# Residual of the last stage taken from stored transposes, with the layer norm's scale moved into the combine weights

**Profile.** The page is one execution under the profiler, slowest core; times in us unless marked ns, Lnnn a source line. Parts: engine busy times, 40 slices in busy tenths (PEclk is TensorE's granted clock), DMA queues, the critical chain, the costliest instruction groups (busy, mean ns, idle before and its releaser), DMA issues.

```text
span 1211.1 us, 31230 instructions
## 1 busy us (share of the span) xinstructions
PE 1169.9 (97%) x12239; PEld 799.3 (66%) x12239; DVE 488.1 (40%) x1556; ACT 685.7 (57%) x1264; POOL 113.3 (9%) x235
## 2 busy tenths in 40 slices
PE   7899999999999999999999999999999899999996
PEld 4566666766666666666676666667677466666764
DVE  1134433343334333443334333446677222222665
ACT  1465555656565556555565655567889433332576
POOL 1000000000000000000000000000000111110763
PEclk8899999999999999999999999999899899999999
DMA  6111211121111211121112111036794699997786
GB/s 192 40 52 51 97 52 50 50 78 71 50 50 61 88 50 50 50 98 52 50 50 82 67 50 50 24 105 132 227 234 143 264 423 421 421 422 305 231 270 201
DMA packets 56113, 165.02 MB, mean 136 GB/s; under 512 B 7444, under 2 KB 33982, under 8 KB 43902
## 3 DMA queue, kind: packets, MB, share of 16 engines
q1 hardware_dynamic: 38462, 151.53, 36.1%
q10 hardware_dynamic: 17600, 12.78, 3.4%
HBM read 141.83 MB, written 22.46 MB: 136 GB/s over the span
## 4 chain that ended last, share of the span: by engine, by line
PE 84%; ACT 6%; DMA 3%; issue 2%; DVE 2%; ACTq 1%; SPq 1%; POOL 0%; DVEq 0%; POOLq 0%
PE psum L552 13%; PE psum L479 11%; PE psum L568 8%; PE psum L496 6%; PE psum L489 6%; PE psum L796 4%; ACT arena L1045 4%; PE psum L500 4%; PE psum L533 4%; PE psum L607 3%; PE psum L583 3%; PE psum L770 3%; DMA arena<-in_w 2%; PE psum L611 2%; PE psum L538 2%
## 5 line engine op out<-in xcount | busy, mean ns | idle before, releaser
L863 ACT ACTIVATE arena<-psum,arena 98x784 f32<-98x784 f32 x384 | 329.8, 911 | 247.2 <-PE psum L552 246.4
L552 PE MATMUL psum<-arena 32*98 32x196 f32 x3072 | 177.5, 344 | 6.4 <-ACT arena L863 6.4
L1161 DVE TENSOR_TENSOR arena<-psum,arena 98x384 f32<-98x384 f32 x64 | 32.7, 553 | 363.4 <-PE psum L611 363.4
L552 PEld LDWEIGHTS psum<-arena 32*98 32x98 f32 x3072 | 114.8, 159 | 66.3 <-issue 56.7
L479 PE MATMUL psum<-arena 128*128 128x392 f32 x384 | 138.6, 510 | 1.5 <-DVE arena L1144 0.8
L479 PEld LDWEIGHTS psum<-arena 128*128 128x128 f32 x384 | 71.5, 193 | 58.4 <-issue 12.2
L568 PE MATMUL psum<-arena 98*32 98x196 f32 x2048 | 98.4, 332 | 0.0
L1079 POOL COPY arena<-arena 98x8 f32 x32 | 26.8, 836 | 731.4 <-DVE arena L1174 731.4
L1144 DVE TENSOR_SCALAR arena<-psum,arena 64x392 f32<-64x392 f32 x64 | 43.4, 678 | 100.6 <-PE psum L500 100.1
L568 PEld LDWEIGHTS psum<-arena 98*32 98x32 f32 x2048 | 59.9, 109 | 30.6 <-issue 16.2
L496 PE MATMUL psum<-arena 128*128 128x392 f32 x192 | 73.4, 518 | 5.7 <-DVE arena L1136 5.7
(11 more groups left out here) (126 smaller groups left out, 1730.4 us busy)
## 6 DMA issues: line engine op xcount, KB each, us to landing
arena<-in_w SPq DMA_DIRECT2D x64, 1152.0 KB, 15.0
arena<-in_x SPq DMA_DIRECT2D x31, 1176.0 KB, 7.5
arena<-residual_rows SPq DMA_DIRECT2D x64, 294.0 KB
residual_rows<-arena SPq DMA_DIRECT2D x32, 294.0 KB
out<-arena ACTq DMA_DIRECT2D x32, 294.0 KB
slot_outputs<-arena ACTq DMA_DIRECT2D x32, 96.0 KB, 7.4
arena<-slot_outputs SPq DMA_DIRECT2D x64, 48.0 KB, 3.9
arena<-row_factors SPq DMA_DIRECT2D x2, 1225.0 KB, 14.2
```

Of the source, the lines that this page charges most:

```text
L552: last = mm(ps_sc[0:TP, c, t * NTOK:(t + 1) * NTOK], k_s[rows, cols(i, t)], qm[p.par][g][rows, i * NTOK:(i + 1) * NTOK], start=True, stop= ...
L863: fn(dst.rearrange("p a t n -> p a (t n)"), ps_sc[0:TP, strips, 0:TWO], ACT.Sigmoid, bias=abias, scale=float(D) ** -0.5).then_inc(sig_done, 1)
```

**Timings so far.**

| | before |
|---|---|
| time, median of 3 runs | 1210.52 us (1205.78 to 1221.99) |
| time of the profiled execution | 1212.9 us |
| its span | 1211.1 us |
| busy: TensorE, ScalarE, VectorE, GpSimd | 1169.9, 685.7, 488.1, 113.3 us |
| bytes moved by DMA | 165.02 MB |
| stretch 1130 to 1200 us (last stage): TensorE, ScalarE, VectorE busy of 70.00 us | 65.16, 52.27, 47.99 us |
| the same stretch: DMA share, rate | 0.86, 266 GB/s |

**Task.**

```python
h = layernorm(h + attention(h))              # h = (x - mean) / sqrt(var + 1e-5)
xn = rms_norm(h, norm_weight);  tok = l2_normalize(xn)
sl = l2_normalize(slots) * scale[:, None]    # 64 slots
logits = einsum('sd,btd->bst', sl, tok)
dispatch_w, combine_w = softmax(logits, -1), softmax(logits, -2)
y = einsum('btd,bst->bsd', xn, dispatch_w)
y = fc2(gelu(fc1(y)))                        # one pair of 192x768 and 768x192 matrices per slot, with biases
out = layernorm(h + einsum('bsd,bst->btd', y, combine_w))
```

**Modification.** The slot stage stores `hT2`, the transposed rows of each pair, in DRAM, and its ring goes from two buffers to four. The last stage loads these (`hq`) in place of the rows, and TensorE transposes them back into PSUM, accumulating, in place of the product with a diagonal of 1/std. The sum in PSUM is thus on the scale of the undivided rows; so the combine weights are multiplied by the standard deviation in the slot stage, and the eps of the last norm becomes eps times std squared, added to the variance by an operation of VectorE of its own. GpSimd's diagonal product is gone. Tokens are split over the two tiles in turn instead of by halves, so an output row in DRAM is 1536 bytes instead of 768. TensorE's loop of the last stage is written out.

```diff
+    t_dram = nc.dram_tensor("rows_transposed", (NPAIR, KP, 2 * KT * NTOK), F32, kind="Internal").ap()
     g_dram = nc.dram_tensor("row_factors", (NB * TT, TP), F32, kind="Internal").ap()
...
-        out_v = out.rearrange("b (t p) d -> p (b t) d", p=TP)
+        out_v = out.rearrange("b (p t) d -> p b (t d)", t=TT)
         block = ctx.enter_context(nc.Block())
...
-            def load_rq(i):
+            def load_hq(i):
                 if later(i, RING):
                     sp.wait_ge(cm_done, i.n - RING + 1)
-                sp.dma_start(rq[i.ring].rearrange("p n d -> p (n d)"),
-                             r_dram[bass.ds(i.n, 1)].rearrange("a p n -> (a p) n")).then_inc(rq_in[i.ring], 16)
+                sp.dma_start(hq[i.ring].rearrange("p u k n -> p (u k n)"),
+                             t_dram[bass.ds(i.n, 1)].rearrange("a p n -> (a p) n")).then_inc(hq_in[i.ring], 16)
+
+            def store_hT(n):
+                sp.wait_ge(hT2_ready, n + 1)
+                sp.dma_start(t_dram[n], hT2[n % RING].rearrange("p u k n -> p (u k n)")).then_inc(t_out[n % RING], 16)
...
             load_factors(1, FIRST, EARLY)
+            for n in range(2):
+                store_hT(n)
             for n in range(ROWS, NPAIR):
                 load_r(n)
-                if n == ROWS + 3:
+                store_hT(n - ROWS + 2)
+                if n == ROWS + 5:
                     store_r(at(IMG2 - 1))
...
                         sp.wait_ge(s, 16 * (IMG2 // 2))
-                if n == 2 * ROWS + 2:
+                if n == 2 * ROWS + 4:
                     sp.wait_ge(gs_ready, 2)
                     sp.dma_start(g_dram[4 * EARLY:, :].rearrange("c p -> p c"), gs[:, 4 * EARLY:], allow_slow_non_contiguous=True).then_inc(g_out, 16)
-                if n == 3 * ROWS - 2:
+                if n == 3 * ROWS:
                     sp.wait_ge(g_out, 32)
                     load_factors(2, EARLY, IMG2)
-                k = (n - ROWS - 3) // 2
+                k = (n - ROWS - 5) // 2
                 if n % 2 and 0 <= k < 2 * WAHEAD:
                     (load_w1, load_w2)[k % 2](k // 2)
+            for n in range(NPAIR - ROWS + 2, NPAIR):
+                store_hT(n)
             sp.wait_ge(yT_ready, NPAIR)
             sp.wait_ge(comb_ready, NPAIR)
+            for s in t_out:
+                sp.wait_ge(s, 16 * (NPAIR // RING))
...
             for u in range(RING):
-                load_rq(ringed(0, u))
+                load_hq(ringed(0, u))
...
                 for u in range(RING):
-                    load_rq(ringed(i, u))
+                    load_hq(ringed(i, u))
                     load_y2(ringed(i, u))
...
                     for u in range(2):
-                        last = mm(bank(2)[NS * u:NS * u + NS, 0:NTOK], slwT[:, k, :], hT2[p.par][:, u, k, :],
+                        last = mm(bank(2)[NS * u:NS * u + NS, 0:NTOK], slwT[:, k, :], hT2[p.ring][:, u, k, :],
                                   start=k == 0, stop=k == KT - 1)
...
                     pe.wait_ge(ob_ready, i.n - RING + 1)
-                pe.wait_ge(rq_in[i.ring], 16 * (i.turn + 1))
-                pe.wait_ge(dg_ready, i.n + 1)
-                for t in range(TT):
-                    for e in range(2):
-                        n = 2 * e + t
-                        mm(bank(2 * i.ring + e)[0:TP, t * D:(t + 1) * D], dg[i.ring][:, n, :], rq[i.ring][:, n, :],
-                           start=t == 0, stop=False)
+                pe.wait_ge(hq_in[i.ring], 16 * (i.turn + 1))
+                for e in range(2):
+                    for t in range(TT):
+                        for k in range(KT):
+                            mm(bank(2 * i.ring + e)[0:TP, t * D + k * KP:t * D + k * KP + KP],
+                               hq[i.ring][:, e, k, t * TP:(t + 1) * TP], ident[0:KP, 0:KP],
+                               start=t == 0 and k == 0, stop=False, is_transpose=True)
                 if isinstance(i.n, int) and i.n == 0:
...
             pe.wait_ge(y2_ready, NPAIR)
-            for u in range(RING):
-                combine(ringed(0, u))
-            with pe.Fori(1, NPAIR // RING) as i:
-                for u in range(RING):
-                    combine(ringed(i, u))
+            for n in range(NPAIR):
+                combine(ringed(n // RING, n % RING))
...
                 act.wait_ge(kept, 2 * last)
-                fn(tmp[:, c], mv[:, c, 1], ACT.Sqrt, bias=eps_c)
+                fn(sd[:, c], mv[:, c, 1], ACT.Sqrt, bias=eps_c)
                 fn(rms[:, c], mv[:, c, 1], ACT.Sqrt, bias=eps2_c, scale=1.0 + EPS)
...
                     act.wait_ge(hT2_done, 2 * p.n + u + 1)
-                    if u == 0 and later(p, 2):
-                        act.wait_ge(lg_done, p.n - 1)
-                    last = fn(hT2[p.par][:, u].rearrange("p k n -> p (k n)"), bank(u)[0:KP, 0:KT * NTOK],
+                    if u == 0 and later(p, RING):
+                        act.wait_ge(lg_done, p.n - RING + 1)
+                        act.wait_ge(t_out[p.ring], 16 * p.turn)
+                    last = fn(hT2[p.ring][:, u].rearrange("p k n -> p (k n)"), bank(u)[0:KP, 0:KT * NTOK],
                               ACT.Identity)
...
                 act.wait_ge(mv4_ready, i.n + 1)
-                fn(sd4[i.ring], mv4[i.ring][:, :, 1], ACT.Sqrt, bias=eps_c).then_inc(sd4_ready, 1)
+                fn(sd4[i.ring], mv4[i.ring][:, :, 1], ACT.Sqrt).then_inc(sd4_ready, 1)
...
                 act.wait_ge(ob_ready, i.n + 1)
-                act.dma_start(out_v[:, bass.ds(4 * i.n, 4), :], ob[i.ring]).then_inc(out_done[i.ring], 16)
+                act.dma_start(out_v[:, bass.ds(2 * i.n, 2), :], ob[i.ring].rearrange("p (b t) d -> p b (t d)", t=TT)).then_inc(out_done[i.ring], 16)
...
                     pool.wait_ge(cm_done, i.n - RING + 1)
-                factor = rstd[:, bass.ds(4 * i.n, 4)].unsqueeze(2).to_broadcast([TP, 4, TP])
-                nc.gpsimd.tensor_tensor(dg[i.ring], ident[0:TP, 0:TP].unsqueeze(1).to_broadcast([TP, 4, TP]), factor,
-                                        ALU.mult).then_inc(dg_ready, 1)
                 copy(cst[i.ring], comb[:, bass.ds(i.n, 1), :].rearrange("p a n -> p (a n)")).then_inc(cst_ready, 1)
...
                 dve.wait_ge(tables_act, build + 1)
-                v.reciprocal(rstd[:, c], tmp[:, c])
+                v.scalar_tensor_tensor(out=es[:, c], in0=sd[:, c], scalar=EPS, in1=sd[:, c], op0=ALU.mult, op1=ALU.mult)
                 table(v.reciprocal(gb[:, c], rms[:, c]), n + 1)
...
                 v.reciprocal(rc2, sm2).then_inc(rc_ready, 1)
-                dve.wait_ge(rc_ready, p.n + 1)
+                dve.wait_ge(rc_ready, 2 * p.n + 1)
+                scale = sd[:, bass.ds(4 * p.n, 4)].rearrange("p (u t) -> p t u", t=TT)
+                v.tensor_tensor(rc2.rearrange("p (t u) -> p t u", t=TT), rc2.rearrange("p (t u) -> p t u", t=TT), scale,
+                                ALU.mult).then_inc(rc_ready, 1)
+                dve.wait_ge(rc_ready, 2 * p.n + 2)
                 v.tensor_tensor(e, e, rc2.unsqueeze(2).to_broadcast([TP, TT * 2, NS]),
...
                         last_op = v.bn_aggr(mv4[i.ring][:, t, :], st4[:, t, :])
-                    last_op.then_inc(mv4_ready, 1)
+                    last_op.then_inc(ag4_ready, 1)
+                    dve.wait_ge(ag4_ready, i.n + 1)
+                    v.tensor_tensor(mv4[i.ring][:, :, 1], mv4[i.ring][:, :, 1], es[:, bass.ds(4 * i.n, 4)], ALU.add
+                                    ).then_inc(mv4_ready, 1)
...
     wqk = np.concatenate([wq[:, 0:MAIN], wk[:, 0:MAIN], wq[:, MAIN:D], wk[:, MAIN:D]], axis=1)
-    x = a["x"].reshape(NB, 3, side, p, side, p).transpose(0, 1, 3, 5, 2, 4)
+    x = a["x"].reshape(NB, 3, side, p, side, p).transpose(0, 1, 3, 5, 2, 4).reshape(NB, PATCH, TP, TT).transpose(0, 1, 3, 2)
     arrays = {
```

More of the change, by code:

```diff
@@ L171, in vit_tower @@
         b2_s = keep.take(128, D)
-        rstd = keep.take(TP, NB * TT)
+        sd, es = keep.take(TP, NB * TT), keep.take(TP, NB * TT)
         tables_at = keep.at
@@ L214, in vit_tower @@
         gsT = p2.take(128, TP)
-        hT2 = [p2.take(KP, 2, KT, NTOK) for _ in range(2)]
+        hT2 = [p2.take(KP, 2, KT, NTOK) for _ in range(RING)]
         zs = [p2.take(128, NTOK) for _ in range(2)]
@@ L238, in vit_tower @@
         assert extra.at <= p2.at
-        dg = [p4.take(TP, 4, TP) for _ in range(RING)]
-        rq = [p4.take(TP, 4, D) for _ in range(RING)]
+        hq = [p4.take(KP, 2, KT, NTOK) for _ in range(RING)]
         y2s = [p4.take(128, D) for _ in range(RING)]
+        p4 = Layout(arena, extra.at)
         cst = [p4.take(128, NTOK) for _ in range(RING)]
@@ L245, in vit_tower @@
         sd4, rs4, nm4 = ([p4.take(TP, 4) for _ in range(RING)] for _ in range(3))
+        assert p4.at <= p2.at
         p4w = Layout(arena, big.at - RING * (3 * F + 2 * FK * D))
@@ L280, in vit_tower @@
         g_in = [sem("g_in_first"), sem("g_in_early"), sem("g_in_late")]
-        rq_in = [sem(f"rq_in{u}") for u in range(RING)]
```

(4 more changed lines are left out.)

**After the run.** The kernel now needs 0.89% more time.

| | before | after |
|---|---|---|
| median time | 1210.52 us | 1226.3 us |
| ratio | | 1.0089, 95% interval 1.0055 to 1.0123 |
| profiled execution: time, span | 1212.9, 1211.1 us | 1260.02, 1257.9 us |
| mean granted clock of it | 0.982 | 0.930 |
| slot stage, first to last copy of slots' inputs | 833.6 to 946.0: 112.4 us | 832.5 to 996.2: 163.7 us |

Slower by about 0.9%, inside the range. Both kernels also have executions in which TensorE stays at its lower clock to the end of the slot stage and which take about 1260 us; the ratio leaves them out, but the profiled execution of the changed kernel is one of them, so its slot stage can't be set against that of the kernel before.

The account below looks back on a forecast made before the run. The prediction took ScalarE's 2.55 us unit to bound the last stage and nearly full DMA engines to burden the slot stage: 1210.5 + 0 (last stage) + 0.2 (end) + about 4 (slot stage) = 1215 us, range 1203 to 1232 us.

Parts of the forecast that it names:

- no gain from taking work off TensorE: Last stage: about 0.7 us per pair leaves TensorE, but ScalarE's unbroken 2.55 us unit stays, so periods stay about 2.5 us.
- 0.48 us: Last stage: slack between VectorE's aggregate and ScalarE's root; the added eps operation, 0.2 us, perhaps 0.3 with wait, fits.
- The 0.2 us expected at the very end: End of the last stage: the chain was to get 0.2 us longer.
- about zero: Last stage: expected gain over its 31 periods, each staying at about 2.5 us.
- about 4 us: Slot stage: expected loss from 9.6 MB more stores, part coming late and stalling ScalarE some us in total.
- 2.9 steps: Slot stage: time load order and four buffers give a store before ScalarE needs its buffer again.
- The strongest way to the other side: Full DMA engines cost up to 32 us and VectorE overruns by 0.2 us per pair: near 1237 us; over 2% slower: 0.10.
- the quiet stretch: End of the slot stage: the only part where the stores' up to 32 us of DMA time would be free.

**Why the prediction was right in its range and wrong in its sum.**

**The main cause of the slower time is the 32 stores of transposed rows in the slot stage (301 KB each), which land late among the weight loads; this is shown where TensorE is kept busy in its long pause early in that stage.** That pause, some 2 us in which TensorE waits for ScalarE's roots and table loads, was followed by a lower clock; eleven products of the identity put into it kept the clock up there. With them the changed kernel took 1220.59 us; with one store instead of 32 it took 1206.51 us, and with all stores and six buffers instead of four 1209.46 us. The kernel before with the same products took 1207.71 us, and with the stores alone added 1219.23 us in the median of the seven executions without a second fall of the clock, 1222.44 us over all eleven. A store landed in 3.6 us at the start of the stage and in 11.5 us among the weights. ScalarE waited 7.2 us in five waits for buffers, TensorE 5.9 us behind it, and the clock dipped between: 0.91 over 40 us, some 3.6 us more by an estimate. The slot stage was 9.0 us longer than that of the kernel before.

**Last stage: no gain from taking work off TensorE. Right.** The step said that the repeating unit is ScalarE's (root, four activations, issue), that some 0.7 us less on TensorE is off the path, and that VectorE's new operation fits into 0.48 us. TensorE's residual went from 1.54 to 0.86 us per pair, its busy share from 0.93 (1130 to 1200 us) to 0.77 (1200 to 1220 us in the changed kernel), the unit stayed ScalarE's, and the new operation (0.17 us and a 0.15 us wait) ended before ScalarE was free. The idler TensorE was even granted less, 0.83 to 0.91 in three windows of 20 us where the kernel before had 1.00, and the pace stayed ScalarE's. The 0.2 us expected at the very end are not seen: from the last store's issue to the end it took 3.1 us, and 3.2 us before.

**Last stage: "about zero". Missed by 2 to 3 us.** From the last copy of the experts' hidden layer to the end it took 101.5 instead of 104.8 us; over the profiled executions of all variants the old last stage took 103.3 to 104.8 us and the new one 101.5 to 102.6 us. About half of the 3.3 us lies ahead of the first root (17.1 instead of 18.7 us): the slots' outputs were asked for 10.6 instead of 12.6 us after that copy; why was not tried. The other half is the 31 periods, 81.27 instead of 82.86 us from the first root to the last store's issue: the root went from 0.30 to 0.21 us, because the change takes away its bias, a tile of constants (the eps is now added on VectorE). 31 times 0.09 would be 2.8 us, of which 1.6 show. The Trainium skill, ScalarE: Activation LUTs, section What ACT_TABLE_LOAD costs, says that each operand by pointer adds about 93 ns to an activation; the 0.09 us of this trace agree. The forecast had said that none of ScalarE's work goes away. That the missing bias is what shortens the periods fits these rows, but no run put the bias back alone.

**Slot stage: "about 4 us". The term of the sum that was too small; it measured 9 us in the stage and 14 us in the time.** The mechanism was named: DMA engines already 0.97 busy, 9.6 MB more, a buffer needed again after some 2.9 steps, ScalarE stalling for late stores. But 2.9 steps of 3.41 us are 9.9 us, and no landing time was set against them. The weight loads in that stretch took 10.6 us to land already in the kernel before, on the same queue; this is its row for 886 to 922 us (loads, KB each, median us from issue to landing):

```profile
arena<-in_w SPq DMA_DIRECT2D x5, 1152.0 KB, 10.6
```

That row says that a store behind them can be late at many steps, not now and then. In the changed kernel with the pause filled, the stores among them landed in 9.0 to 12.8 us and ScalarE waited five times. In the time the term was 14.1 us: 11.1 us go with two more buffers, and the 3 us left, which would be the price of the traffic, are within the spread. The rest of what the forecast said of the slot stage held: with one store only, all else of the change in, the stage took 108.3 us against 108.6 us, so VectorE's multiply costs nothing.

**The strongest way to the other side did not come out.** It had the DMA engines full at 298 GB/s and VectorE's addition overrunning its slack. With the stores in, the same engines moved 335 GB/s from 900 to 920 us, where the kernel before moved 268 GB/s (both with the pause filled): a busy share of 0.97 had room left. VectorE's addition ended before ScalarE was free. Its time of 1237 us is not worked out in the forecast: 32 us of DMA time and 31 times 0.2 us on top of 1210.5 us are about 1249 us, and how much of it the quiet stretch takes was not said.

**Sum.** The forecast was 1210.5 + 0 + 0.2 + 4 = 1215 us. The ratio of 1.0089 is 10.8 us more than 1210.5; the median was 1226.3 us. With terms from the runs, 14 for the stores less 2 to 3 for the last stage gives 11 to 12 us; the two kernels with the pause filled differ by 12.9 us. That the median fell inside 1203 to 1232 us is in part luck: the clock, which the forecast left out, put nine of 23 executions at 1244 to 1261 us.

**What the forecast did not have: the clock.** In the kernel before, TensorE stood still for 2.04 us while ScalarE loaded tables, and its granted clock fell from 1.00 (2.4 GHz) to 0.50 (1.2 GHz); a slot step then took 6.26 instead of 3.41 us. This stood some 30 us ahead of the window that the forecast read, and one more step at the lower level is 2.85 us, most of the forecast's term. The stores act here too: in the changed kernel a wait of 2.39 us for a store left TensorE idle for 2.13 us and the clock fell a second time; with the stores alone in the kernel before, the pause filled, a wait of 3.22 us did the same. Executions of 1244 to 1249 us, like that last one, came in one of four and four of eleven with all stores, four buffers and the pause filled, and in none of twenty with one store or with six buffers. The Trainium skill, TensorE: Matmul & The Clock Gate, section What's actually happening, has the engine at half rate by default, with activity to release it, and just these two levels; the levels agree with 0.50 and 1.00 here. That activity releases it is not what this trace shows: it has TensorE busy for all 20 us from 920 to 940 us and the clock at 0.50.

**What stays open.** In the kernel as it was timed, without the products in the pause, the waits and the length of the stretch at the lower clock are mixed. Six buffers without those products left no wait for a store in the profiled execution and yet gave 1222.97 us at best in four executions, which speaks against the waits as the whole cost there. The mean granted clock points the same way: the changed kernel had 0.959 to 0.973 in its 14 executions at 1217 to 1230 us, and 0.974 to 0.975 with the pause filled at 1217 to 1221 us, while in later batches the kernel before had 0.985 to 0.990 in those at 1204 to 1208 us. So for the 10.8 us measured, the stores as the cause are shown where the clock is held up in the pause. How the cost divides without that, between waits and a later return of the clock, is not settled, and why the return comes after 13 us in one execution and not before the end of the stage in another is not either.

**What to carry to other kernels.**

A buffer that a store has to free is safe only if its ring covers the landing time in the busiest stretch of that queue; read the landing time of the large loads there, and set it against the steps that the ring leaves times the length of a step. Moving work off an engine that waits anyway buys nothing, while a constant operand on the engine that sets the pace costs it every time. Where a tuned stage runs at the upper clock, count the idle stretches of TensorE that a new wait can make: what follows them may cost more than the wait.

**What the runs showed of the hardware that was not expected.**

- After an idle stretch of 2.04 to 2.95 us of TensorE in this stage the granted clock fell to 0.50. It then stayed there for 13 us in one execution and for about 130 us in another, with TensorE busy all the time until 990 us, some 120 us. With waits of up to 1.89 us, in the changed kernel with the pause filled, its mean was 0.91 over the 40 us from 900 to 940 us. With eleven products of the identity in the pause, 1.14 us of which was left idle, it stayed at 1.00 there; the kernel before then took 1207.71 us, with nine of ten runs between 1204.53 and 1211.54 us.
- In the last stage of the changed kernel TensorE, busy 0.75 to 0.81 of the time, was granted 0.83 to 0.91 in windows of 20 us, and 1.00 in the kernel before at a busy share of 0.92 to 0.93.
- Stores of 294 KB landed in 3.6 us where few weight loads ran beside them, in 11.5 us (four buffers) and in 14.6 us (six) among loads of 1152 KB of the same queue, at 282 to 335 GB/s; the same DMA engines moved 422 GB/s in the expert stage.
- A root of 98x4 values took 0.30 us with a bias from a tile and 0.21 us without.
